# A tower of embedding, attention and gated layer on one core: the second norm's rows turned through device memory and VectorE squares instead of TensorE

## The chip, the core and the metric

The kernel runs on one core of a Trainium2 chip. The metric is the device time of one execution in microseconds (us): 530.08 us, the median of three runs (529.18 to 531.4).

## What is computed

A batch of 64 x 128 = 8,192 tokens, each a row of 256 float32 numbers, goes through three layers:

```
h = table[ids];  h += 0.1 * (h @ W_exp[dom].T) @ W_proj[dom].T   for the token's own domain, if it has one
h += attention(layernorm(h)) @ Wo.T + bo        (16 heads of 16; a token sees only keys 4 positions apart)
h += softmax_max(n @ Wg + bg) * (n @ We + be),  n = layernorm(h)
```

The last line scales one expert's output by the largest of 8 gate probabilities. In the kernel the attention falls apart into groups of 16 tokens, so scores are computed in squares of 32 x 32.

## The kernel before

The tokens are cut into 32 chunks of 256. Every engine runs the same chunks through its own list of small functions. A function that stands in an engine's `step` under `chunk_of(lag)` works, in step n, on chunk n - lag, so one step touches up to a dozen chunks at different depths, and the order of the calls in `step` is that engine's instruction order. Nothing else sets the order: engines meet only by semaphores, and `after(engine, sem, c, back)` waits until chunk c - back has been counted. `LAST_LAG` is 12, so there are 44 steps. The lag numbers of two engines have no common zero; only the waits tie them.

What TensorE (PE) does for one chunk: `turn_base` (four 128 x 128 transposes by matrix product), `spread_domains`, `expert_product`, `token_projection`, `turn_xn1`, `k_product`, `q_product`, `v_product`, `score_product` (16 mask products and 128 small ones), `context_product` (128 small ones), `output_product`, `turn_xn2`, `feed_forward`. Each of the seven large products is 12 matrix products of 128 x 128 by 256 (264 for `feed_forward`), because each operand is split in a rounded high part and a low rest and three of the four products of parts are added. They are written by `features_out` (L897) and `tokens_out` (L910), which also put `idle` no-ops between their two halves: 2 before. `turn` is L882, the scores are L994 and L1003, the context is L1019. In a step PE's order is k, q, context (lag 8), domains, output (9), expert (2), turn_xn1 (5), turn_base (1), token (3), v (6), scores (6), turn_xn2 (10), feed_forward (11).

The path of the second norm, which the change cuts open: `second_residual` on VectorE (DVE, L729) writes h2; `statistics(1)` and `aggregate(1)` (DVE, L689, L701) give mean and variance; `layernorm_scalars(1)` on GpSimd (POOL, L321 to L334) makes scale and shift; `normalise(1)` on ScalarE (ACT, L454) writes xn2, with tokens on partitions; `turn_xn2` on PE puts features on partitions, in a bank of PSUM; `save_xn2_hi` (ACT, L484) rounds it, `save_xn2_lo` (DVE, L677) takes the rest, with one input in PSUM and one in SBUF; `feed_forward` multiplies; the gate's five small steps and `final_residual` (DVE, L801) end the chunk, and `store` (SyncE, SP, L258) writes it out.

Other lines that the steps below touch: `take_max`, `shift_scores`, `sum_probs`, `turn_probs` (DVE, L735, L741, L748, L758, the last a transpose of 32 x 32 squares in 128 x 1024); `save_expert_lo`, `save_ctx_lo`, `add_output_bias` (POOL, L340, L347, L357, each 128 x 512 with two inputs in SBUF); `divide_probs` (POOL, L364); the weights' split (DVE, L601); `gather` (POOL, L302); the 26 no-ops that PE runs first (L1069). PSUM has 8 banks: scores and context share 0 to 3, and every other product's bank is also used by two or three others, which is why PE's functions hold so many waits.

## Time and profile before

| | us |
|---|---|
| median of three runs | 530.08 |
| the profiled execution | 530.35 |
| its span, first to last instruction | 528.5 |
| PE busy (matrix products, ends modelled) | 489.8 |
| DVE busy | 417.0 |
| POOL busy | 335.9 |
| ACT busy | 333.0 |

The span is what the trace shows; 1.85 us of the profiled execution lie outside it. PE's busy time counts overlapping products once. The granted clock of PE is a mean of 0.985 over the span. The four compute engines overlap, so their busy times do not add up to the span.

### The profile page before, as it was taken

How to read it: one execution, taken by the hardware profiler on the slowest of the kernel's cores; microseconds unless marked ns; L12 is line 12 of the kernel's file. 1: busy time of each engine (PE TensorE's matmuls, PEld its weight loads, DVE VectorE, ACT ScalarE, POOL GpSimd, SP SyncE). 2: the span in 40 equal slices, each digit the busy share in tenths (PEclk: the TensorE clock that was granted, in tenths of full speed). 3: DMA queues.
4: the chain of work that ended last, by engine and by line, in shares of the span. 5: the costliest groups of instructions: out<-in, count | busy, mean ns of one | idle time of the engine just before them, and what ended most of it. 6: DMA issues, size and time to landing. Idle time of an engine off the chain costs nothing.

```text
span 528.5 us, 26839 instructions
## 1 busy us (share of the span) xinstructions
PE 489.8 (93%) x11850; PEld 463.2 (88%) x11850; DVE 417.0 (79%) x889; ACT 333.0 (63%) x650; POOL 335.9 (64%) x488
## 2 busy tenths in 40 slices
PE   1989899999999999999999999999999999989783
PEld 1789799999999999999999999999999999889672
DVE  2778678888888887888888888887888888877784
ACT  3366566776677676766676676766766766666441
POOL 5585667776667766677667666666677654543540
PEclk9999899999999999999999999999999999998897
DMA  6010000010111111101111111101111000000011
GB/s 203 25 41 24 24 22 24 24 43 24 43 44 42 45 32 34 43 24 43 43 43 42 34 33 43 43 24 44 43 42 43 24 24 24 24 22 24 24 41 61
DMA packets 14648, 20.50 MB, mean 39 GB/s; under 512 B 2373, under 2 KB 12487, under 8 KB 14535
## 3 DMA queue, kind: packets, MB, share of 16 engines
q1 hardware_dynamic: 11462, 10.36, 5.9%
q0 software_dynamic: 3072, 8.43, 5.8%
q8 instruction: 96, 1.57, 1.2%
q14 instruction: 18, 0.14, 0.1%
HBM read 10.39 MB, written 8.39 MB: 36 GB/s over the span
## 4 chain that ended last, share of the span: by engine, by line
PE 89%; issue 3%; DVE 3%; ACT 2%; POOL 1%; DMA 1%; DVEq 0%; POOLq 0%
PE ps L910 34%; PE ps L897 26%; PE ps L882 9%; PE ps L1019 9%; PE ps L1003 8%; PE ps L994 2%; PE ps L931 1%; DMA row<-table,id_sb 1%; POOL row L302 1%; DVE ln_raw L689 0%; ACT xn L454 0%; DVE base_lo L665 0%; ACT k_slots L503 0%; DVE xn_lo L677 0%; DMA id_sb<-ids 0%
## 5 line engine op out<-in xcount | busy, mean ns | idle before, releaser
L340 POOL TENSOR_TENSOR expert_lo<-expert_t,expert_hi 128x512 fp32r<-128x512 f32 x32 | 41.2, 1287 | 86.8 <-ACT expert_hi L489 86.8
L364 POOL TENSOR_TENSOR attention<-probs,prob_inv 128x1024 f32<-128x1024 f32 x32 | 61.4, 1918 | 34.4 <-DVE prob_inv L753 34.4
L503 ACT ACTIVATE k_slots<-ps,k_bias,const_sb 128x256 f32<-128x256 f32 x128 | 61.7, 563 | 26.4 <-PE ps L897 26.4
L302 POOL DMA_INDIRECT row<-table,id_sb x64 | 64.8, 1013 | 17.3 <-issue 14.5
L454 ACT ACTIVATE xn<-h,ln_shift,ln_rstd 128x256 f32<-128x256 f32 x128 | 69.3, 593 | 0.9 <-POOL ln_shift L334 0.9
L735 DVE TENSOR_REDUCE score_max<-ps 128x32 f32<-128x1024 f32 x32 | 39.2, 1224 | 22.8 <-PE ps L1003 22.7
L1003 PE MATMUL ps<-k_slots,q_t 32*32 32x64 f32 x4096 | 51.4, 224 | 6.0 <-issue 5.9
L748 DVE TENSOR_REDUCE prob_sum<-probs 128x32 f32<-128x1024 f32 x32 | 39.0, 1220 | 20.5 <-ACT probs L523 20.3
L1019 PE MATMUL ps<-probs_t,v_sb 32*32 32x64 f32 x4096 | 48.1, 226 | 7.4 <-issue 4.1
L1003 PEld LDWEIGHTS ps<-k_slots,q_t 32*32 32x32 f32 x4096 | 42.6, 103 | 11.8 <-issue 9.0
L1019 PEld LDWEIGHTS ps<-probs_t,v_sb 32*32 32x32 f32 x4096 | 41.2, 103 | 13.4 <-issue 7.1
L466 ACT ACTIVATE xn_hi<-ps 128x512 fp32r<-128x512 f32 x32 | 19.2, 599 | 48.9 <-PE ps L882 48.9
L324 POOL TENSOR_TENSOR ln_rstd<-ln_var,minus_half 128x2 f32<-128x2 f32 x64 | 45.4, 709 | 5.0
L689 DVE BATCH_NORM_STATS2 ln_raw<-h 128x6 f32<-128x256 f32 x128 | 47.3, 412 | 0.2
L347 POOL TENSOR_TENSOR ctx_lo<-ctx_t,ctx_hi 128x512 fp32r<-128x512 f32 x32 | 41.2, 1288 | 9.5 <-ACT ctx_hi L477 9.5
L518 ACT ACTIVATE v_sb<-ps 128x512 f32<-128x512 f32 x32 | 19.1, 596 | 39.9 <-PE ps L910 39.9
L882 PE MATMUL ps<-const_sb,xn 128*128 128x128 f32 x256 | 40.9, 283 | 3.5 <-ACT xn L454 3.1
L897 PE MATMUL ps<-base_hi,w_exp_hi 128*128 128x256 f32 x128 | 38.6, 302 | 2.9 <-DVE base_lo L665 2.5
L910 PE MATMUL ps<-wf_hi,xn_hi 128*128 128x264 f32 x128 | 39.2, 306 | 2.3 <-issue 2.3
L357 POOL TENSOR_TENSOR h_bo<-h,bo_sb 128x512 f32<-128x512 f32 x32 | 41.0, 1282 | 0.0
L709 DVE SCALAR_TENSOR_TENSOR expert_t<-dom_row,const_sb,ps 128x256 f32<-128x256 f32 x64 | 27.9, 477 | 16.4 <-PE ps L897 16.3
L910 PE MATMUL ps<-wo_hi,ctx_hi 128*128 128x256 f32 x128 | 39.6, 309 | 0.0
(124 smaller groups left out, 1807.3 us busy)
## 6 DMA issues: line engine op xcount, KB each, us to landing
out<-out_sb SPq DMA_DIRECT2D x32, 256.0 KB, 2.9
row<-table,id_sb POOLq DMA_INDIRECT x64, 3.4
out_sb<-w_proj SPq DMA_DIRECT2D x1, 256.0 KB, 2.8
out_sb<-w_exp SPq DMA_DIRECT2D x1, 256.0 KB, 3.0
h<-wo SPq DMA_DIRECT2D x1, 256.0 KB, 2.7
wf_sb<-we SPq DMA_DIRECT2D x1, 256.0 KB, 3.2
h<-wq SPq DMA_DIRECT2D x1, 256.0 KB, 4.1
h<-wk SPq DMA_DIRECT2D x1, 256.0 KB, 4.5
```

The lines of the kernel that those rows point to most:

```text
L302: pool.indirect_dma_start(row[c.quad][:, t, :], None, table, bass.IndirectOffsetOnAxis(id_sb[:, 2 * c.k + t:2 * c.k + t + 1], 0))\
L324: pool.tensor_tensor(L["rstd"][p][:, :], L["var"][p][:, :], minus_half[:, :], ALU.pow)\
L340: pool.tensor_tensor(expert_lo[c.par][:, :, :], expert_t[c.par][:, :, :], expert_hi[c.par][:, :, :].bitcast(FP32), ALU.subtract)\
L364: pool.tensor_tensor(attention[c.par][:, :, :], probs[c.par][:, :, :], prob_inv[c.par][:, :].unsqueeze(2).to_broadcast([128, 32, BLOCK]), ...
L454: last = act.activation(dst[p][:, t, :], src[c.quad][:, t, :], ACT.Identity, scale=L["rstd"][p][:, t:t + 1], bias=L["shift"][p][:, t:t + 1])
L503: last = act.activation(k_slots[c.par][:, a, s, :], ps_k[:, a, :], ACT.Identity, scale=in_slot[:, s:s + 1], bias=k_bias[:, s, a:a + 1])
L689: last = dve.bn_stats(L["raw"][c.par][:, t, :], src[c.quad][:, t, :])
L882: last = pe.transpose(dst[:, a, t * TILE:(t + 1) * TILE], src[:, t, a * 128:(a + 1) * 128], ident)
L897: last = pe.matmul(dst[:, m, :], w[:, a, m * 128:(m + 1) * 128], src[:, a, :], start=(a == 0 and n == 0), stop=(a == HALVES - 1 and n == 2))
L910: last = pe.matmul(dst[:, t, :], src[:, a, t * TILE:(t + 1) * TILE], w[:, a, :], start=(a == 0 and n == 0), stop=(a == HALVES - 1 and n == 2))
L1003: last = pe.matmul(ps_scores[32 * b:32 * b + 32, r, n:n + 2, :], q_t[c.par][rows, a, cols], k_slots[c.par][rows, a, :, cols], start=False, ...
L1019: last = pe.matmul(ps_ctx[32 * r:32 * r + 32, b, :, 32 * n:32 * n + 32], v_sb[c.third][rows, t, 128 * a + 32 * r:128 * a + 32 * r + 32], p ...
```

## The change

The four transposes of xn2 leave PE. Instead SP writes the chunk's xn2 to a scratch tensor in device memory (`xn2_out`, one transfer of 256 rows of 1 KB), waits for it, and reads it back in four transfers (`xn2_in`, each to 32 partitions, 512 pieces of 128 bytes), so that each 32 x 32 square lies in the partitions that it needs after turning; DVE then turns all 16 squares of each 32 partitions in one transpose of 128 x 512 (`turn_xn2`), into SBUF. `save_xn2_hi` and `save_xn2_lo` read that tile instead of PSUM. xn2's lags grow: `feed_forward` goes from lag 11 to 14 on PE, `LAST_LAG` from 12 to 16, h2 gets six buffers. v and the attention output move to other PSUM banks, and with them many waits.

All step orders are new. PE's is domains (lag 1), token (3), feed_forward (14), k (6), context (8), q (6), v (7), expert (1), turn_xn1 (5), turn_base (0), output (9), scores (6), and `add_up_v_bias` now comes ahead of the first `turn_base`. DVE's is take_max and shift_scores (9), first_residual (5), max_gate (16), statistics(1) (12), shift_gate (16), save_xn2_lo (15), sum_gate (16), aggregate(1) (12), sum_probs (9), best_probability (16), invert_sums (9), final_residual (16), add_ctx_odd (10), turn_xn2 (14), statistics(0) (5), turn_probs (9), mask_experts (3), save_xn1_lo (7), second_residual (11), save_base_lo (2), aggregate(0) (5). SP's loads at the start are: ids, w_exp, wf, columns, wo, mask, w_proj, constants, the three of q, k and v, bias rows. The no-ops in each large product are 3 (4 in the expert and token products) instead of 2, and 107 instead of 26 run first.

The core of the diff (comments name the function where only its lines are shown; the step lists and the waits for PSUM banks are left out):

```diff
-LAST_LAG = 12
+LAST_LAG = 16
...
-        self.k, self.par, self.third, self.quad = k, k % 2, k % 3, k % 4
+        self.k, self.par, self.third, self.quad, self.sixth = k, k % 2, k % 3, k % 4, k % 6
...
-        h2 = bufs(4, "h2", [128, 2, DIM])
+        h2 = bufs(6, "h2", [128, 2, DIM])
...
+        xn2_rows = [nc.dram_tensor(f"xn2_rows{p}", (CHUNK, DIM), FP32, kind="Internal").ap() for p in range(2)]
+        xn2_squares = bufs(2, "xn2_squares", [128, HALVES, CHUNK // BLOCK, BLOCK])
+        xn2_t = bufs(2, "xn2_t", [128, HALVES, CHUNK])
...
-        ps_base_t, ps_xn1_t, ps_xn2_t = halves(5), halves(6), halves(4)
+        ps_base_t, ps_xn1_t = halves(5), halves(6)
...
-        ps_k, ps_q, ps_v, ps_attn = halves(5), halves(4), halves(7), halves(5)
+        ps_k, ps_q, ps_v, ps_attn = halves(5), halves(4), halves(5), halves(4)
...
+            def xn2_out(c):
+
+                after(sp, xn2_saved, c)
+                wait_past(sp, squares_in[c.par], 64 * (c.k // 2))
+                sp.dma_start(xn2_rows[c.par].rearrange("(t p) f -> p t f", t=2), xn2[c.par][:, :, :])\
+                  .then_inc(rows_out[c.par], 16)
+
+            def xn2_in(c):
+
+                sp.wait_ge(rows_out[c.par], 16 * (c.k // 2 + 1))
+                after(sp, xn2_turned, c, 2)
+                squares = xn2_rows[c.par].rearrange("(k r) (a j n) -> j r a k n", r=BLOCK, a=HALVES, n=BLOCK)
+                for j in range(4):
+                    sp.dma_start(xn2_squares[c.par][32 * j:32 * j + 32, :, :, :], squares[j])\
+                      .then_inc(squares_in[c.par], 16)
...
# gather, on POOL
+                after(pool, h1_saved, c, 4)
# normalise, on ACT
+                    wait_past(act, rows_out[c.par], 16 * (c.k // 2))
# save_xn2_hi, on ACT
-                act.activation(xn2_hi[c.par][:, :, :], ps_xn2_t, ACT.Copy).then_inc(xn2_hi_saved, 1)
+                act.activation(xn2_hi[c.par][:, :, :], xn2_t[c.par][:, :, :], ACT.Copy).then_inc(xn2_hi_saved, 1)
# save_xn2_lo, on DVE
+                after(dve, xn2_turned, c)
                 after(dve, xn2_hi_saved, c)
-                dve.tensor_tensor(xn2_lo[c.par][:, :, :], ps_xn2_t, xn2_hi[c.par][:, :, :].bitcast(FP32),
+                dve.tensor_tensor(xn2_lo[c.par][:, :, :], xn2_t[c.par][:, :, :], xn2_hi[c.par][:, :, :].bitcast(FP32),
...
+            def turn_xn2(c):
+
+                dve.wait_ge(squares_in[c.par], 64 * (c.k // 2 + 1))
+                dve.transpose(xn2_t[c.par][:, :, :].rearrange("p a n -> p (a n)"),
+                              xn2_squares[c.par][:, :, :, :].rearrange("p a k n -> p (a k n)")).then_inc(xn2_turned, 1)
# on PE
-            def turn_xn2(c):
-
-                after(pe, xn2_saved, c)
-                after(pe, h1_saved, c, -7)
-                after(pe, xn2_lo_saved, c, 1)
-                turn(xn2[c.par], ps_xn2_t, xn2_turned)
...
             def add_up_v_bias(c):
 
+                pe.wait_ge(s_columns, 16)
+                pe.wait_ge(s_wf, 32)
+                pe.wait_ge(s_wo, 16)
...
-            for _ in range(26):
+            for _ in range(107):
                 pe.nop(hint="fill", nofuse=True)
```

## Rows read from the trace of the kernel before

**Rows 1.** The profile page: busy time, share and instructions of each engine.

```profile
PE 489.8 (93%) x11850; PEld 463.2 (88%) x11850; DVE 417.0 (79%) x889; ACT 333.0 (63%) x650; POOL 335.9 (64%) x488
```

**Rows 2.** Busy time by stage, with granted clock, DMA share and GB/s.

```profile
120.00:440.00 320.00, 316.01 (x7921) 301.33 (x7919) 266.94 (x577) 217.21 (x427) 219.69 (x315) 1.00 0.13 37
500.00:528.50 28.50, 17.47 (x240) 16.03 (x239) 17.67 (x54) 9.80 (x21) 8.24 (x15) 0.86 0.16 55
```

**Rows 3.** Waits of PE from 120 to 440 us: in total, times, longest.

```profile
PE ps L1003 <- issue: 3.6, 13, 0.5
```

**Rows 4.** Waits of the whole run, the longest in total.

```profile
POOL expert_lo L340 <- ACT expert_hi L489: 86.8, 30, 5.5
```

**Rows 5.** Timeline of PE: start, duration, what, idle before it.

```profile
154.27 0.33 PE L994 MATMUL ps<-mask_bf,ident_bf 32*32 32x256 bf16 x16
154.39 1.22 PE L1003 MATMUL ps<-k_slots,q_t 32*32 32x64 f32 x96
155.80 0.41 PE L1003 MATMUL ps<-k_slots,q_t 32*32 32x64 f32 x32 [0.19 <-issue]
156.13 0.66 PE L882 MATMUL ps<-const_sb,xn 128*128 128x128 f32 x4
156.54 0.37 PE L910 MATMUL ps<-wf_hi,xn_hi 128*128 128x264 f32 x1
...
259.02 0.33 PE L994 MATMUL ps<-mask_bf,ident_bf 32*32 32x256 bf16 x16
```

**Rows 6.** Groups of like instructions: busy, mean ns of one, idle before.

```profile
L758 DVE STREAM_TRANSPOSE probs_t<-attention 128x1024 f32<-128x1024 f32 x32 | 39.3, 1228 | 0.1
...
L677 DVE TENSOR_TENSOR xn_lo<-ps,xn_hi 128x512 fp32r<-128x512 f32 x32 | 21.8, 681 | 0.0
```

**Rows 7.** DVE's idle time in one step, from its timeline.

```profile
306.12 1.23 DVE L735 TENSOR_REDUCE score_max<-ps 128x32 f32<-128x1024 f32 x1 [0.49 <-PE ps L1003]
308.04 0.17 DVE L770 TENSOR_REDUCE gate_max<-ps 128x2 f32<-128x16 f32 x1 [0.69 <-PE ps L910]
...
312.38 1.22 DVE L748 TENSOR_REDUCE prob_sum<-probs 128x32 f32<-128x1024 f32 x1 [0.50 <-ACT probs L523]
```

**Rows 8.** One subtraction alone and another beside POOL (line L601; timelines).

```profile
L601 DVE TENSOR_TENSOR w_proj_lo<-out_sb,w_proj_hi x1: 685/685/685, 12.8 to 12.8; 128x512 fp32r<-128x512 f32 x1
...
40.94 2.37 DVE L601 TENSOR_TENSOR wf_lo<-wf_sb,wf_hi 128x528 fp32r<-128x528 f32 x1
...
41.45 1.28 POOL L357 TENSOR_TENSOR h_bo<-h,bo_sb 128x512 f32<-128x512 f32 x1
```

**Rows 9.** DMA: whole run; SP's queue up to 12 us; one issue of SP.

```profile
q8 instruction: 96, 1.57, 1.2%
...
out<-out_sb SPq DMA_DIRECT2D x32, 256.0 KB, 2.9
...
q1 hardware_dynamic: 2758, 1.97, 54.0%
...
6.57 0.47 SPq L239 DMA_DIRECT2D h<-wv  x1
```

**Rows 10.** The end: PE's timeline, then the chain of waits.

```profile
511.93 0.28 PE L910 MATMUL ps<-wo_hi,ctx_lo 128*128 128x256 f32 x1
...
518.03 1.49 PE ps L910 x12
...
520.53 1.28 issue
521.81 2.07 PE ps L910 x12
...
525.45 0.39 DVEq L65
```

**Rows 11.** PE's first no-ops, and its first product.

```profile
L1069 PEldq NOP  x26: 13/13/13, 0.8 to 2.7; - x26
...
9.85 1.09 PE L882 MATMUL ps<-const_sb,row 128*128 128x128 f32 x4 [9.85 <-DMA row<-table,id_sb]
```

More of the change, by code:

```diff
@@ L178, in build_lm_tower @@
         out_stored = [sem(f"out_stored{p}") for p in range(2)]
+        rows_out = [sem(f"xn2_rows_out{p}") for p in range(2)]
+        squares_in = [sem(f"xn2_squares_in{p}") for p in range(2)]
         dom_cast, expert_lo_saved, h1_bo_saved, normalised, ctx_lo_saved = (
@@ L286, in step @@
                         load_w_exp(c)
-                if (c := chunk_of(2)) is not None:
+                if (c := chunk_of(16)) is not None:
+                    store(c)
+                if (c := chunk_of(12)) is not None:
+                    xn2_out(c)
+                if (c := chunk_of(0)) is not None:
+                    if c.k == 0:
+                        load_wf(c)
+                    if c.k == 0:
+                        load_columns(c)
+                    if c.k == 0:
+                        load_wo(c)
                     if c.k == 0:
                         load_mask(c)
+                if (c := chunk_of(12)) is not None:
+                    xn2_in(c)
             run_steps(step)
@@ L688, in statistics @@
                 for t in range(2):
[L689 removed]
+                    last = dve.bn_stats(L["raw"][c.par][:, t, :], src[c.quad if w == 0 else c.sixth][:, t, :])
                 last.then_inc(ln_raw[w], 1)
@@ L806, in step @@
             def step(chunk_of):
+                if (c := chunk_of(1)) is not None:
+                    if c.k == 0:
+                        widen_mask(c)
                 if (c := chunk_of(9)) is not None:
+                    take_max(c)
+                    shift_scores(c)
+                if (c := chunk_of(1)) is not None:
+                    if c.k == 0:
+                        fill_vectors(c)
+                if (c := chunk_of(4)) is not None:
+                    if c.k == 0:
+                        split_biases(c)
@@ new lines, in step @@
+                if (c := chunk_of(5)) is not None:
+                    first_residual(c)
+                if (c := chunk_of(16)) is not None:
+                    max_gate(c)
+                if (c := chunk_of(1)) is not None:
+                    if c.k == 0:
+                        split_w_proj(c)
+                if (c := chunk_of(12)) is not None:
+                    statistics(1, c)
+                if (c := chunk_of(16)) is not None:
+                    shift_gate(c)
+                if (c := chunk_of(6)) is not None:
+                    if c.k == 0:
+                        split_qkv(c)
@@ new lines, in step @@
+                if (c := chunk_of(15)) is not None:
+                    save_xn2_lo(c)
+                if (c := chunk_of(16)) is not None:
+                    sum_gate(c)
+                if (c := chunk_of(12)) is not None:
+                    if c.k == 0:
+                        split_wf(c)
+                    aggregate(1, c)
+                if (c := chunk_of(9)) is not None:
+                    sum_probs(c)
+                if (c := chunk_of(16)) is not None:
+                    best_probability(c)
@@ L808, in step @@
+                if (c := chunk_of(9)) is not None:
+                    invert_sums(c)
+                if (c := chunk_of(8)) is not None:
+                    if c.k == 0:
+                        fold_feed_forward_bias(c)
+                if (c := chunk_of(9)) is not None:
+                    if c.k == 0:
+                        split_wo(c)
+                if (c := chunk_of(16)) is not None:
+                    final_residual(c)
+                if (c := chunk_of(10)) is not None:
                     add_ctx_odd(c)
+                if (c := chunk_of(14)) is not None:
+                    turn_xn2(c)
@@ L809, in step @@
+                if (c := chunk_of(5)) is not None:
+                    statistics(0, c)
                 if (c := chunk_of(1)) is not None:
```

283 lines of the change are left out of this document (112 added, 171 removed).

## The prediction

> **What bounds the kernel now.** I read the page first, then the stages, then PE's waits and its timeline. PE is busy for 489.8 of 528.5 us and DVE for 417.0 [rows 1]. A mean over stages says little, so I took the middle, 120 to 440 us: PE is busy for 316.0 of 320, at full granted clock, DVE for 266.9, ACT for 217.2, POOL for 219.7 [rows 2]. In that stretch PE never waits for another engine; its only listed idle time is 3.6 us before the score products, "issue" [rows 3]. POOL on the other hand idles, 86.8 us of it for expert_hi alone [rows 4]. So in the middle the time is PE's instruction stream, and a step takes (259.02 - 154.27) / 7 = 14.96 us [rows 5]. At the end it is otherwise: of the last 28.5 us PE is busy for 17.5 [rows 2], and a chain through all engines sets the time.
>
> **The sum** is made against the profiled execution, 530.35 us, which is 0.27 above the median of 530.08.
>
> *The turns leave PE.* From the first turn of xn2 to the first product of feed_forward are 156.54 - 156.13 = 0.41 us [rows 5]. All 32 go. One lies in the last chain and is counted there; 31 x 0.41 = -12.7 us.
>
> *More no-ops.* Nine more per chunk (23 against 14). The 26 at the start are spaced by (2.7 - 0.8) / 25 = 0.076 us [rows 11]. Inside the large products PE's sequencer runs ahead of the array, since the no-ops of today leave no gap that the list of waits shows [rows 3]: I take 0. Without that cover nine cost 0.68 us a step, 22 us in all. The 107 at the start last until 0.8 + 107 x 0.076 = 8.9 us, and PE's first product waits for the gathered rows until 9.85 [rows 11]: 0, and 1 us at most, because add_up_v_bias now stands there too. That function leaves its later place, so the fill gets it back.
>
> *DVE.* The new turn is half as wide as turn_probs (1.228 us [rows 6]): 0.6 us a step, bounds 0.5 and 1.2. DVE's load in the middle is 266.9 / 320 x 14.96 = 12.5 us a step [rows 2]; it becomes 13.1, of a step of 14.5. Its visible idle time in one step is 0.49 + 0.69 + 0.50 us and more [rows 7], all of it waiting for PE or ACT. The turn fits in.
>
> *save_xn2_lo with both inputs in SBUF.* Today it takes 0.681 us, one input in PSUM [rows 6]. The same subtraction in SBUF takes 0.685 alone, but 2.37 where POOL's 1.28 us addition ran beside it: it ended at 43.31, 0.58 after POOL [rows 8]. The loss is 1.68 us there; the bounds per step are 0 and 1.7. The Trainium skill (SBUF — State Buffer, Who interferes with whom) says that a DVE instruction with two SBUF inputs and a GpSimd instruction that reads SBUF lock each other out for a whole instruction; the trace agrees with its 2.37. DVE has about 1.4 us a step to spare (14.5 - 13.1), so a wait behind one of POOL's 1.28 us operations uses it up but hardly lengthens the step. From my lining up of the orders, save_xn2_lo comes about where POOL does save_expert_lo and save_ctx_lo in a row, so I charge +1 us over the whole run; it is a rival too.
>
> *The trip.* Writing is the same transfer as a store: 2.9 us from issue to landing [rows 9]. Reading is 2,048 pieces of 128 bytes. From above: SP's packets up to 12 us took 0.54 x 16 x 12 / 2,758 = 0.038 us each, most of them far longer than 128 bytes [rows 9], so 2,048 x 0.038 / 16 engines = 4.9 us; from below the store's 2.9 us again. The whole trip is 6 to 9 us. In the middle xn2 is written late in PE's step c + 10 and DVE turns it in step c + 12, over 20 us later: hidden. SP has nothing else but the store, which by then is four chunks older and out. POOL's gather also waits for h1 of four chunks back, which is there a step before.
>
> *The last chain.* Today it runs from the end of the last output product (511.93 + 0.28 = 512.2) to 528.5: 16.3 us [rows 10]. The new one has in addition the write (2.9), three more issues ahead of the last read (0.47 each [rows 9]: 1.4), its landing (2.9, bounds 2 and 5) and the transpose (0.6), and lacks the turn (0.4): +7.4. The 1.28 us of "issue" ahead of the last feed_forward [rows 10] may or may not be there again; I take half off: +6.7.
>
> *Products behind it.* With feed_forward three lags further back, and turn_xn2's waits gone, five feed_forwards instead of three are left when the last output product ends. They fit into the waits of that chain. Two, at 1.49 us [rows 10], leave the busy part: -3.0.
>
> *Fill.* The first chunk needs as many PE steps to reach the k product as before, and the first feed_forward comes later, but PE has the other chunks to work on: 0, bounds -1 and +3.
>
> *Instruction supply.* The gap of 0.19 us at 155.80 sits inside one stream of identical products [rows 5]. Queue q8 brought 1.57 MB in 96 transfers of 1.2% x 16 x 528.5 / 96 = 1.06 us each [rows 9], that is 16 KB, three a step. A step of PE has 740 products and weight loads, 14 no-ops and, by the waits that don't fit on an instruction, 14 more; after the change 732 + 23 + 13. Both are 768, three transfers of 256 instructions, so the borders stay at the same place in each step. Counted on from the gap at 155.80 with the new orders and the 107 no-ops, they fall just behind the start of the context product, just behind its end (inside q) and in the middle of the scores. The context's 256 dense instructions leave the transfer between the first two about as little time as the scores do now, and the small packets of the trip compete with it. Bounds: -3.6 us (all gaps of rows 3 gone) to +0.6 us a step (three late transfers of 0.2). I take +2. The Trainium skill (Runtime: NRT & Kernel Launch, Instruction fetch mechanics) calls the crossing of such a border mostly hidden. By it this term would be -3.6; the trace has 13 gaps in 320 us.
>
> Sum: -12.7 + 1 + 6.7 - 3.0 + 0 + 2 = -6.0, so 524.3 us.
>
> **Rivals.**
>
> *A, DVE becomes the bound.* Each save_xn2_lo loses the full 1.7 us [rows 8] and so pushes DVE to 14.8 us plus what it waits for ACT in the gate, 0.1 to 0.3. The step is then 14.8 to 15.0, nothing is gained in the middle, and the tail's 6.7 - 3.0 is lost: 530.35 + 3.7 = 534. It decides once DVE's extra passes 1.4 us a step. For it: the 2.37 us row. Against: POOL idles a third of the time and only about half of its rest is in wide operations, and one wait ends with one operation of 1.28 us.
>
> *B, instruction supply (the other side).* The trip's 2,304 packets a chunk lengthen the transfers of q8, and PE starves at each border in the dense stretches. The point from which it decides is 8 us more than I charge, 0.25 us a step. At 0.6 us a step over 28 steps: 524.3 - 2 + 17 = 539. For it: gaps exist now, up to 0.5 us [rows 3], with DMA at 0.13 of its capacity [rows 2]. Against: the trip adds only 0.1 to 0.3 to that share.
>
> *C, the trip outlasts its cover.* There are two buffers, so a trip with its turn may take two steps, 29 us. If the strided read took 19 times the store's 2.9 us, 55 us, a chunk would leave every (55 + 2.9) / 2 = 29 us: 32 x 29 = 930 us. The Trainium skill (VectorE: DVE Perf Modes, The three transpose paths) warns that a plain copy which turns by its strides is 19 times slower than the transposing transfer. Here the trip only sorts pieces of 128 bytes and the packets of rows 9 speak for microseconds.
>
> *D, better.* No gap at the borders and a short tail: 530.35 - 12.7 - 3.0 - 3.6 + 4.5 = 515.5.
>
> **How the numbers follow.** Forecast 0.61, A 0.12, B 0.10, C 0.02, D 0.15. What a measurement can tell from no change is about 0.5%, 2.65 us: faster is below 527.4, slower above 532.7. The forecast's own spread is 518 to 530; 0.54 of its 0.61 lie below 527.4, the rest within. D is faster. A is split, half same, half slower. B and C are slower. That gives faster 0.69, same 0.13, slower 0.18. The range leaves out C, half of B and the lower part of D: 514 to 536.
>
> **What the profile would show.** Right: no PE row of line L882 for xn2; PE still without waits for engines in the middle; starts of the mask products 14.5 to 14.6 us apart; DVE's busy share above 0.88 in the middle; save_xn2_lo with a mean above 0.9 us and single ones up to 2; the transpose at 0.6; issue to landing of the write about 2.9 and of each read 2 to 5; q8 again 96 or 97 transfers; the stretch from the last output product to the end 21 to 24 us. Wrong: PE rows that wait for DVE in the middle (A); "issue" before context or q products over 10 us in all (B); turn_xn2 waiting for a DMA in the middle (C).

## The result

The changed kernel takes 538.26 us (median of 4 runs, 535.4 to 540.76), the kernel before 530.74 in the same comparison (529.18 to 534.5): 1.0164 times as long, interval 1.0118 to 1.0209. The whole interval lies above 1, so the change made the kernel slower; the time is outside the forecast's range on the upper side, 14.0 us over the forecast of 524.3. The profiled execution took 539.09 us, its span 536.9 us, at a mean clock of 0.976.

The page of the profile after, its line of TensorE (PE) and of the other engines against [rows 1], and its DMA lines against [rows 9]:

```profile
PE 485.3 (90%) x11722; PEld 454.0 (85%) x11722; DVE 438.7 (82%) x921; ACT 335.6 (63%) x650; POOL 342.7 (64%) x488
...
q1 hardware_dynamic: 87750, 27.15, 20.4%
q0 software_dynamic: 3072, 8.43, 5.8%
q8 instruction: 96, 1.57, 1.2%
...
xn_rows<-xn SPq DMA_DIRECT2D x32, 256.0 KB, 3.8
```

PE has 128 products less and is busy for 4.5 us less, and the span is 8.4 us longer. So PE idles more, or is slower. The stages say where. First the middle, all engines, columns as in [rows 2]:

```profile
120.00:440.00 320.00, 313.10 (x7751) 297.40 (x7752) 280.92 (x588) 218.77 (x425) 224.85 (x317) 0.99 0.28 70
```

And three short stretches ahead of it, of PE alone:

```profile
102.00:108.00 6.00, 4.92 (x146) 0.75 0.22 35
120.00:126.00 6.00, 5.25 (x40) 0.72 0.08 14
138.00:144.00 6.00, 5.98 (x37) 0.72 0.11 25
```

In the middle PE is busy for 313.1 of 320 us where it was busy for 316.0 [rows 2], though it has less to do. In three short stretches ahead of it the mean granted clock is 0.72 to 0.75, which at the two levels of 1.2 and 2.4 GHz is half clock for about half of each. The waits of PE, first from 95 to 150 us, then from 120 to 440 us (compare [rows 3]):

```profile
PE ps L1058 <- issue: 2.6, 2, 1.6
PE ps L937 <- issue: 1.9, 1, 1.9
PE ps L950 <- issue: 0.7, 1, 0.7
```

```profile
PE ps L937 <- issue: 6.1, 13, 1.9
PE ps L1058 <- issue: 1.6, 1, 1.6
```

The first fence is the earlier stretch, the second the later one. No other engine is named in them. The waits sit in the context product (L1058) and at the head of the q product (L937), where before they sat in the scores.

To compare stages I took from each stretch what its products need back to back at full clock (0.12 us for one of 128x256, 1.4 us for the 128 of a context, and so on, from undisturbed rows). What is left is loss, each figure from the one profiled execution of its kernel:

| loss of PE, us | 0 to 80 | 80 to 150 | 150 to 440 | 440 to the end | all | products need |
|---|---|---|---|---|---|---|
| before | 26.7 | 2.2 | 7.8 | 23.9 | 60.6 | 467.8 |
| after | 25.9 | 13.0 | 12.7 | 30.8 | 82.5 | 454.4 |

The products need 13.4 us less, as the forecast had it, and 21.9 us of loss come on top: 10.8 in steps 9 to 13, 4.9 in the middle, 6.9 at the end, less 0.8 at the start. The windows are fixed in time, so a faster kernel comes to its end earlier within them; the sums are exact, the borders between stages are not.

### The profile page after: what moved, and what is told of

It reads as the page before. It is cut to its first block, busy times and chain, and to the rows that moved or that the text cites. A ratio compares the mean times of both kernels' runs of the same rounds, so it can differ in the third digit from the quotient of the medians.

```text
span 536.9 us, 27270 instructions
## 1 busy us (share of the span) xinstructions
PE 485.3 (90%) x11722; PEld 454.0 (85%) x11722; DVE 438.7 (82%) x921; ACT 335.6 (63%) x650; POOL 342.7 (64%) x488
## 4 chain that ended last, share of the span: by engine, by line
PE 83%; issue 5%; DVE 3%; DMA 3%; POOL 2%; SPq 2%; ACT 1%; DVEq 0%; POOLq 0%
PE ps L950 32%; PE ps L937 27%; PE ps L1041 8%; PE ps L1058 8%; PE ps L922 5%; PE ps L1032 2%; DMA xn_rows<-xn 1%; SPq L280 1%; PE ps L971 1%; DMA h<-wo 1%; POOL row L330 1%; DMA row<-table,id_sb 1%; POOL expert_lo L369 0%; DMA xn_squares<-xn_rows 0%; DVE score_max L773 0%
## 5 line engine op out<-in xcount | busy, mean ns | idle before, releaser
L1058 PE MATMUL ps<-probs_t,v_sb 32*32 32x64 f32 x4096 | 48.6, 225 | 4.8 <-issue 3.4
L376 POOL TENSOR_TENSOR ctx_lo<-ctx_t,ctx_hi 128x512 fp32r<-128x512 f32 x32 | 48.8, 1524 | 4.9 <-ACT ctx_hi L508 4.9
L1058 PEld LDWEIGHTS ps<-probs_t,v_sb 32*32 32x32 f32 x4096 | 41.7, 103 | 11.0 <-issue 5.1
L1041 PEld LDWEIGHTS ps<-k_slots,q_t 32*32 32x32 f32 x4096 | 44.4, 103 | 7.2 <-issue 5.0
L542 ACT ACTIVATE q_t<-ps,q_bias,q_scale 128x256 f32<-128x256 f32 x64 | 32.7, 563 | 28.0 <-PE ps L937 27.8
L937 PE MATMUL ps<-xn_hi,wq_hi 128*128 128x256 f32 x128 | 41.8, 327 | 6.2 <-issue 6.1
L554 ACT ACTIVATE probs<-probs 128x1024 f32<-128x1024 f32 x32 | 33.8, 1055 | 18.5 <-DVE probs L779 18.5
L796 DVE STREAM_TRANSPOSE probs_t<-attention 128x1024 f32<-128x1024 f32 x32 | 39.7, 1240 | 4.7 <-POOL attention L394 3.2
L937 PE MATMUL ps<-base_hi,w_exp_hi 128*128 128x256 f32 x128 | 36.7, 287 | 4.6 <-DVE base_lo L696 4.6
```

The source lines that it names most:

```text
L376: pool.tensor_tensor(ctx_lo[c.par][:, :, :].rearrange("p a (t b q) -> p (a t) b q", t=2, b=BLOCKS), ctx_t[c.par][:, :, :].rearrange("p b ( ...
L937: last = pe.matmul(dst[:, m, :], w[:, a, m * 128:(m + 1) * 128], src[:, a, :], start=(a == 0 and n == 0), stop=(a == HALVES - 1 and n == 2))
L1041: last = pe.matmul(ps_scores[32 * b:32 * b + 32, r, n:n + 2, :], q_t[c.par][rows, a, cols], k_slots[c.par][rows, a, :, cols], start=False, ...
L1058: last = pe.matmul(ps_ctx[32 * r:32 * r + 32, b, :, 32 * n:32 * n + 32], v_sb[c.third][rows, t, 128 * a + 32 * r:128 * a + 32 * r + 32], p ...
```

## Two places of the loss in the trace after

**The borders of instruction fetches.** PE's timeline in a context product ahead of the steady steps (start, duration, what, idle before it):

```profile
118.77 0.43 PE L1058 MATMUL ps<-probs_t,v_sb 32*32 32x64 f32 x12
120.75 0.33 PE L1058 MATMUL ps<-probs_t,v_sb 32*32 32x64 f32 x11 [1.55 <-issue]
121.01 0.39 PE L937 MATMUL ps<-xn_hi,wq_hi 128*128 128x256 f32 x1
...
121.71 0.28 PE L937 MATMUL ps<-xn_hi,wq_lo 128*128 128x256 f32 x1
...
122.08 0.41 PE L937 MATMUL ps<-xn_hi,wq_lo 128*128 128x256 f32 x1
122.30 0.42 PE L937 MATMUL ps<-xn_hi,wq_hi 128*128 128x256 f32 x1
122.51 0.41 PE L937 MATMUL ps<-xn_lo,wq_hi 128*128 128x256 f32 x1
```

And the same place in a steady step:

```profile
240.34 1.48 PE L1058 MATMUL ps<-probs_t,v_sb 32*32 32x64 f32 x128
241.74 0.39 PE L937 MATMUL ps<-xn_hi,wq_hi 128*128 128x256 f32 x1
241.97 0.28 PE L937 MATMUL ps<-xn_lo,wq_hi 128*128 128x256 f32 x1
242.09 0.28 PE L937 MATMUL ps<-xn_hi,wq_lo 128*128 128x256 f32 x1
242.33 0.39 PE L937 MATMUL ps<-xn_hi,wq_hi 128*128 128x256 f32 x1
```

Between two products of one and the same instruction group PE stands still for 1.55 us; from 122.08 on the products start 0.21 us apart instead of 0.12, that is at half clock, for 3.4 us. Three such stalls of over 1 us, at 104.19, 120.75 and 138.02, were each followed by 3.4 us of half clock. Not every stall of that length is: behind the one of 1.16 us at 491.24 the clock stayed full, and so it did in two of the runs below (e1_lock, 1.84 us at 65.78; e4_long, 1.35 us at 120.73). In the steady step no gap is marked, yet the q products start 0.23, 0.12 and 0.24 us apart: small holes that no list of waits shows. The border foretold "just behind its end (inside q)" is at the second of them. The first, behind the first q product, is not the border's: a_shift and a_mid, whose borders lie elsewhere, have it too, with 0.22. Counted in instructions, the marked stalls inside the score and context products stand whole multiples of 256 apart, to within one instruction, from the first to the drain, in both kernels and in every run below.

Why steps 9 to 13 fare worse, the prediction had not seen. It counted 768 instructions in a *steady* step. Steps 9 to 13, before feed_forward starts, have 739 in the changed kernel. So from step to step the borders walk on by 29 places, straight through the context product, where 256 instructions pass in 1.4 us. Before, feed_forward started in step 11, and the walk was short.

**The tail.** The chain of waits at the end, from SyncE's (SP's) part for the last chunks on (start, duration, what):

```profile
505.90 2.64 DMA xn_rows<-xn
...
511.90 2.58 DMA xn_rows<-xn
...
517.88 0.62 SPq L265
...
518.60 2.57 DMA xn_rows<-xn
...
523.14 2.58 DMA xn_squares<-xn_rows
525.72 0.03 issue
525.74 0.72 DVE xn_t L749
...
526.49 0.64 ACT xn_hi L515
...
527.22 0.70 DVE xn_lo L709
527.92 1.39 issue
529.31 2.99 PE ps L950 x12
```

The last output product ends at 509.5, so the tail is 27.4 us, where it was 16.3 before and 23.0 foretold. Term by term against the chain of before [rows 10]: the last chunk's rows start for memory 9.1 us behind that product instead of the 5.2 us after which its turn began, because SP is still busy with the chunk before (5.9 to 6.7 us for each: write, landing, four reads, store); the trip and its turn are 518.60 to 526.46, 7.9 us, where 7.8 were foretold; the two halves 1.5 instead of 0.6; the last feed_forward 2.99 instead of 2.07. Off the chain are the 1.9 us that the feed_forward of the chunk before and its gate took there.

The 1.39 us of "issue" is no fetch. DVE's timeline shows the final sum of the chunk before, on which feed_forward's bank waits:

```profile
522.84 0.88 DVE L839 SCALAR_TENSOR_TENSOR out_sb<-ps,gate_best,h 128x256 f32<-128x256 f32 x2
...
528.23 0.88 DVE L839 SCALAR_TENSOR_TENSOR out_sb<-ps,gate_best,h 128x256 f32<-128x256 f32 x2
```

They end at 523.72 and 529.11; PE's products start at 523.92 and 529.31, both 0.20 later. The chain of waits names no releaser for a wait on several semaphores here, and calls it issue.

That SP is on the chain is not so in every kernel with this tail. In e1_lock, e2_lock_shift, a_shift, a_mid and e4_long, whose tails are as long (27.0 to 28.2 us), the chain of the last 20 us runs through the feed_forwards, each waiting for the final sum of the chunk before. The two limits are of nearly the same length.

## The experiments

Ratios are to the kernel before, run on the same chip in the same comparison. "Tail" is the time from the end of the last output product to the end of the span; "middle" is the loss of 150 to 440 us, in the one profiled execution of each; an empty cell was not worked out. a_shift, a_mid, e1_lock, e2_lock_shift and e4_long are edits of the kernel after, those with b of the kernel before. All others are e2_lock_shift with the edit that is told.

| run | ratio (interval) | 80 to 150 | middle | tail |
|---|---|---|---|---|
| before | 1 | 2.2 | 7.8 | 16.3 |
| after | 1.0164 (1.0118 to 1.0209) | 13.0 | 12.7 | 27.4 |
| e1_lock | 1.0118 (1.0080 to 1.0157) | 6.2 | 15.3 | 27.6 |
| e2_lock_shift | 0.9952 (0.9909 to 0.9996) | 4.1 | 7.6 | 27.0 |
| e3_sp | 0.9940 (0.9911 to 0.9969) | 4.3 | 5.9 | 28.4 |
| e4_long | 1.0109 (1.0077 to 1.0141) | | | 28.2 |
| b1_shift | 0.9997 (0.9949 to 1.0045) | 2.6 | 8.5 | 16.1 |
| e5_lag13 | 0.9946 (0.9908 to 0.9984) | 3.4 | 6.0 | 26.6 |
| e6_double | 1.0261 (1.0174 to 1.0349) | 3.6 | 14.4 | 28.2 |
| e7_warm | 0.9902 (0.9864 to 0.9939) | 4.5 | 6.1 | 27.2 |
| a_shift | 0.9975 (0.9945 to 1.0005) | 9.4 | 5.1 | 28.2 |
| f1_tail | 0.9900 (0.9856 to 0.9943) | 4.0 | 5.6 | 26.4 |
| f2_tail_dve | 0.9987 (0.9961 to 1.0013) | 5.3 | 9.1 | 28.4 |
| b2_warm | 1.0053 (1.0024 to 1.0082) | 2.2 | 10.6 | 18.7 |
| b3_dense | 1.0329 (1.0262 to 1.0396) | 2.8 | 10.9 | 15.9 |
| a_mid | 0.9987 (0.9947 to 1.0027) | 10.1 | 5.8 | 27.9 |
| g1_short | 1.5451 (1.5323 to 1.5580) | | | |
| h1_act | 0.9921 (0.9892 to 0.9950) | 4.4 | 5.8 | 29.5 |
| h2_act_warm | 0.9866 (0.9827 to 0.9905) | 4.4 | 6.6 | 25.5 |

### The borders

e1_lock adds no-ops to PE's stream until each step from 9 to 13 has 768 instructions, and in steps 1 to 5 to keep the count of the whole a multiple of 256:

```diff
+            WARM = {1: 22, 2: 22, 3: 22, 4: 22, 5: 22}
+            PADS = {9: 30, 10: 29, 11: 29, 12: 29, 13: 29}
...
+            def pad(part):
+                n = PADS.get(at[0], 0)
+                for _ in range(n * (part + 1) // 6 - n * part // 6):
+                    pe.nop(hint="fill", nofuse=True)
```

> The changed kernel with no-ops only: 29 or 30 more in each of PE's steps 9 to 13, which lack feed_forward, so that these steps too hold 768 instructions, and 22 in each of steps 1 to 5 while PE waits; the borders of 256 then lie in steps 9 to 13 where they lie in all later ones. Theory 1 (the 10.8 us lost between 80 and 150 us come from borders that walk through the dense stretches, and from the half clock after each stall): about 8 to 10 us faster than the changed kernel, 528 to 530 us, no half clock between 100 and 150 us, no gap over 0.6 us there. Theory 2 (the trip's packets slow all transfers of instructions): unchanged, 538. Theory 3 (DVE or the chain through the other engines sets these steps): unchanged or slower, since no-ops only add.

The loss of 80 to 150 us fell from 13.0 to 6.2 and no half clock is left there, so the walk is what caused it. But the whole came only 0.5% down, with intervals that overlap. Before 80 us 2.8 us were lost anew: the 22 no-ops in each of steps 1 to 5, which end by 44 us, moved the borders behind them by 110 instructions, and at one of them, in the first context product, PE now stalled for 1.84 us (at 65.78). The steady steps lost 2.6 us more, with their borders in the same places; why stays open.

e2_lock_shift is the same with the borders 48 instructions later:

```diff
-            for _ in range(107):
+            for _ in range(59):
```

> As the run with steps 9 to 13 filled up, but 48 no-ops fewer at the start, so that every border of 256 lies 48 instructions later in the work: about 64 instructions into the context product, 62 behind its end and 188 into the scores, instead of 16, 14 behind its end and 140. Theory 1: each border then has 3.5 us or more of work ahead of the next, the q product falls from a mean of 1.98 to 1.5 us, a step to 14.4 us, and the run is 5 to 8 us faster than with the filled steps alone: 521 to 525 us. Theory 2: the gaps go where the borders go, their sum in the middle stays at 4 us or more and the time does not change. Theory 3: unchanged.

This one number brought 1.7%, about 9 us, against e1_lock. The middle's loss went from 15.3 to 7.6. (The profiled execution of e2_lock_shift, 527.04 us, is 2.7 us faster than its median, so what its stages show is a little too good.)

e4_long leaves the borders and makes the reads coarser: 2 KB rows in the place of 128-byte pieces. The squares then hold other data, and the last layer works on those.

> The changed kernel with the four reads in rows of 2 KB instead of pieces of 128 bytes: xn2 is not sorted into squares, so the last layer works on wrongly ordered data; all else, the count of transfers, bytes, waits and instructions, is the same. Theory 1: the gaps stay where they are and the time falls by 0 to 3 us against the changed kernel. Theory 2 (the 2,048 small packets a chunk delay the instructions): the gaps before q and context go, and the time falls by 10 us or more, to 528 or below.

The stalls stayed: 11 before the q products in the middle where the kernel after has 12, and the one at 120.7 us again, with 1.35 us where it was 1.55. One transfer of q8 took 1.07 us on average in the middle here, 1.07 in the kernel after and 1.11 in the kernel before. So the many small packets don't slow the instruction fetches, and the contention of rival B is refuted at the size that it needed: the time is 0.5% below that of the kernel after, with intervals that overlap. One thing was better from 80 to 150 us: the three stalls were 0.6, 1.4 and 1.4 us long instead of 1.1, 1.6 and 1.9, and no half clock followed them (mean granted clock 1.00 there, 0.93 in the kernel after). Whether the small packets made that difference, one profile of each can't tell.

b1_shift shifts the borders of the kernel before:

```diff
-            for _ in range(26):
+            for _ in range(71):
```

> The kernel before, with 71 instead of 26 no-ops at the head of TensorE's stream, so that each 256-instruction border comes 45 instructions later: in a steady step at context, just behind q and in the middle of the scores instead of the places where the stalls of the trace stand. Theory 1 (what the borders cost depends on where in the step they fall): the loss of TensorE in the middle 290 us falls from 7.8 us to 2 to 4, the whole comes 4 to 7 us below the kernel before, at about 525 where that takes 531. Rival (the gain of the shifted version of the changed kernel came from something else than the border's place): within 1.5 us of the kernel before.

The time didn't move, against the theory. Its stalls did, with the border, 45 instructions toward the head of the scores, and there were 10 in the middle, of 0.2 to 0.5 us, in the place of 11. The kernel before was on no bad place and found no better one here.

a_shift is the changed kernel with 59 no-ops for 107, and nothing else.

> The changed kernel with nothing edited but the count of no-ops at the head of TensorE's stream, 59 instead of 107, so every border comes 48 instructions later; steps 9 to 13 still have 739 instructions. Theory 1 (the border's place in the steady steps costs 5 to 8 us, the walk of steps 9 to 13 costs about as much again, wherever it starts): it comes out between the changed kernel and the one locked and shifted, 0.6 to 1.4 per cent below the changed kernel, at about 0.999 to 1.008 of the kernel before. Theory 2 (the place alone did it, the lock did nothing): it equals the locked and shifted one, 0.991 to 0.999 of the kernel before. Rival (it takes both): 1.009 to 1.02.

```profile
156.43 0.33 PE L1032 MATMUL ps<-mask_bf,ident_bf 32*32 32x256 bf16 x16
...
242.49 0.33 PE L1032 MATMUL ps<-mask_bf,ident_bf 32*32 32x256 bf16 x16
```

```profile
160.78 0.33 PE L1032 MATMUL ps<-mask_bf,ident_bf 32*32 32x256 bf16 x16
...
248.76 0.33 PE L1032 MATMUL ps<-mask_bf,ident_bf 32*32 32x256 bf16 x16
```

These are the mask products of a_shift, then of the kernel after, each time six steps apart: 14.34 and 14.66 us a step, before 14.96. Over all steps from 150 to 415 us the means are 14.35 and 14.81. From 1.0164 to 0.9975 is 1.9%, about 10 us, for the place of the borders alone. The time of the 48 no-ops themselves is not in it: PE's first transposes start at 10.20 us instead of 12.40, but by 80 us the lead is down to 0.1. Locking the walk on top (e2_lock_shift) brought 0.2%, which is less than the intervals can tell.

a_mid takes 83 no-ops.

> The changed kernel with 83 no-ops, half way between its own 107 and the 59 of the shifted one: borders at 40 of context, 10 of v and 164 of the scores. Theory (a border stalls where its fetch leaves under 2.45 us ahead of it; behind context and all of q that is 1.2 us of context and 2 us of other products, so nothing or little): as the shifted one, 0.994 to 1.002 of the kernel before. Rival (the cost falls evenly with the shift): half way, 1.005 to 1.009.

It lies with a_shift, not half way. The cost has a step: of the three places tried, only the one in q, directly behind the context, costs something in the steady steps.

b3_dense puts two borders of the kernel before into each score product, with 242 no-ops.

> The kernel before with 242 instead of 26 no-ops at the head of TensorE's stream and nothing else: in each steady step two borders fall into the 144 score products, 256 instructions apart, so a whole block lies in products that run at 11 ns. Theory (the cost of the borders belongs to the place, not to the change: what the changed kernel paid in its steps 9 to 13 this one pays in all): a stall of 1 to 1.9 us in each of 21 or more steps, with a slower clock behind the longer ones, TensorE's loss in the middle 290 us up from 8 us to 25 to 80, the whole 20 to 90 us over the kernel before. Rival (the kernel before is insensitive to the place, as the shift by 45 showed, and what hurt the changed kernel is its new order or its transfers): within 5 us of the kernel before.

```profile
PE ps L1003 <- issue: 5.2, 10, 0.7
```

That is PE's list of waits from 150 to 440 us. It is slower by 3.3%, but by another road than expected: the loss of the middle rose by 3 us only, not by 17 or more. Of the 20.7 us of its span 9.5 are lost in the first 80 us (its 242 no-ops end when the gathered rows have long been there, and the first product starts at 18.7 instead of 9.9), and 7.5 from 440 us on, where borders stall for 1.7, 1.9, 2.0 and 2.3 us. So a block that lies wholly in dense products is not enough for a long stall in each step. In all kernels with stalls the resumption came 2.2 to 3.2 us behind the start of the fetch of q8 ahead of it; what makes a fetch start when it does I could not read out. Which places are bad I can say only for the orders that ran.

### What bounds the steps, and what a turn costs

e6_double turns xn1 twice and takes eight no-ops out for it.

> The changed kernel with borders locked and shifted (529.8 us), with the four transposes of xn1 done twice; eight of the step's no-ops make room, so a step still has 768 instructions. Theory (TensorE bounds the steady state, a group of four transposes costs what my sum took, 0.41 us): the steps grow by 0.41 us and the whole by 32 times that, 13 us, to 541 to 545. Rival (VectorE, at 82 per cent, or the handing over between engines has become the bound, so that TensorE has slack): under 5 us, to 530 to 535. Between the two: TensorE is the bound only in a part of the steps.

```profile
155.45 0.33 PE L1036 MATMUL ps<-mask_bf,ident_bf 32*32 32x256 bf16 x16
...
247.19 0.33 PE L1036 MATMUL ps<-mask_bf,ident_bf 32*32 32x256 bf16 x16
247.31 0.99 PE L1045 MATMUL ps<-k_slots,q_t 32*32 32x64 f32 x74
248.68 0.77 PE L1045 MATMUL ps<-k_slots,q_t 32*32 32x64 f32 x54 [0.39 <-issue]
```

The step is (247.19 - 155.45) / 6 = 15.29 us against 14.37 of e2_lock_shift. Of the 0.92 us 0.41 are what four transposes take in the rows of before [rows 5]; 0.3 on average is a new stall in the scores, up to 0.7 long and listed in 14 of the 19 steps of the middle, since the edit shifted the orders against the borders by eight; 0.2 stay open. PE is the bound with no slack, as the prediction had it, and an experiment that changes an order by eight instructions is not clean of the borders: the 16 us in all are over the foretold 13, and more than the turns.

### The tail

e3_sp reads the squares one step later than it writes the rows.

```diff
-                if (c := chunk_of(12)) is not None:
+                if (c := chunk_of(13)) is not None:
                     xn2_in(c)
```

> As the run with the borders moved, and SyncE issues the four reads of a chunk one step later, behind the write of the next chunk, instead of waiting 2.6 us for the write of the same chunk. Theory of the tail (SyncE is serial there: write, wait for its landing, four issues of 0.63 us, store, 6.6 us a chunk): the distance of the last writes falls from 6.6 to about 4 to 5 us and the time from the last output product to the end from 27.4 to 21 to 24 us; in all 3 to 6 us faster than the run with the borders moved. Rival (the tail is set by PE's feed_forward behind out_saved and by the cold clock): under 1 us.

Tail 28.4: nothing gained. The chain runs through the feed_forwards at half clock (2.7 to 3.0 us), xn2_lo, and the wait of 1.39 us for the final sum, as it did in e2_lock_shift already; SP's queue was not what bounded that one.

e5_lag13 takes feed_forward and all that hangs on it one step earlier, four rounds in the tail instead of five.

> The changed kernel with borders locked and shifted (529.8 us), and feed_forward with all that hangs on it one step earlier (lag 13 instead of 14). Theory (behind the last tokens_out each feed_forward costs a whole round of about 4.5 to 5 us, since its bank waits for the residual sum of the one before): four rounds are left behind the last w_proj product instead of five, the tail falls from 27 us to 22 to 23.5, and the whole comes 3.5 to 5 us below, at 525 to 526. Rival (the tail is set by the trip of the last chunk, or the trip no longer fits into the shorter lag): tail 26 to 28 us and the whole within 1.5 us, or later by a wait in every step, above 545.

Tail 26.6: the four rounds took 5.7 to 7.0 us each, now with SP's queue on the chain.

e7_warm keeps PE at work between the last feed_forwards:

```diff
...
+                if c.k >= 28:
+                    for n in range(16):
+                        pe.matmul(ps[:, 0, 0:256], parts_of["wk"][0][:, 0, 0:128], parts_of["wk"][0][:, 1, :],
+                                  start=True, stop=True)
```

> The changed kernel with borders locked and shifted (529.8 us), and 16 products of 128x256 with no use, ahead of the waits of the last four feed_forwards. Theory 1 (in the tail each feed_forward runs at half clock, 2.7 to 3.0 us instead of 1.5, because TensorE idled 2.4 to 3.1 us before it): the last feed_forwards take 1.5 to 1.7 us, the tail falls from 27 us to 21 to 24, the whole by 3 to 6 us. Theory 2 (other engines set the rounds and the slow clock is covered): within 1.5 us. A loss of up to 2 us is possible where the added products outlast the wait.

The ratio fell by 0.5%, with intervals that overlap; the tail stayed at 27.2, the last products still took 2.67, and the chain went over to SP's queue.

f1_tail is e3_sp and e7_warm together; f2_tail_dve also puts VectorE's xn2_lo ahead of the gate; b2_warm is the kernel before with the 16 products.

> The changed kernel, locked and shifted, with both edits of the tail at once: SyncE reads the squares one step after it wrote the rows, and 16 products with no use stand ahead of each of the last four feed_forwards. Theory (two chains of nearly the same length set the tail, the rounds of feed_forward at half clock, 5.1 to 5.5 us each, and SyncE's write, landing and four reads of each chunk, 6.6 us each; each edit alone met the other): the time behind the last w_proj product falls from 27 us to 20 to 23, the whole to 4 to 6 us below the locked and shifted kernel, 0.984 to 0.989 of the kernel before. Rival (a third thing, as VectorE's order, holds the rounds): no more than the warm clock alone gave, 0.990.

> As the one with both edits of the tail, and VectorE subtracts xn2_lo of a chunk ahead of the gate's maximum of the chunk before instead of behind its shift. Theory (in each round of the tail the next feed_forward waits 1.39 us behind xn2_lo for the gate and the final sum of the chunk before, which stand behind it on VectorE; ahead of the gate it lies beside TensorE's product): 0.5 to 0.7 us less in each of four rounds, 2 to 3 us in all. Rival (VectorE then waits in every step for the high half from ScalarE, and the gate comes later): the same or up to 5 us more.

> The kernel before, with the same 16 products with no use ahead of its last four feed_forwards, which ran at half clock too. If the warm clock is what a tail gains: 1 to 4 us less than the kernel before, 0.993 to 0.998 of it; rival (there the wait for the transpose sets the rounds): within 0.2 per cent. It is the fair partner of the changed kernel with a mended tail.

f1_tail equals e7_warm: its reads of chunk 30 stood behind the write of chunk 31, which left at 504.5, and its chain runs through that. f2_tail_dve lost 4.6 us against f1_tail. In its place ahead of the gate, xn2_lo meets another operation of POOL, and here is its row for 150 to 440 us:

```profile
L709 DVE TENSOR_TENSOR xn_lo<-xn_t,xn_hi 128x512 fp32r<-128x512 f32 x20 | 28.1, 1406 | 0.0
L376 POOL TENSOR_TENSOR ctx_lo<-ctx_t,ctx_hi 128x512 fp32r<-128x512 f32 x20 | 25.8, 1288 | 0.0
```

It takes 1.41 us, and POOL's ctx_lo is back at the 1.29 of before: the lock of the shared port, turned round against VectorE, and the step grew from 14.4 to 14.55. This is rival A's mechanism, at 0.7 us of VectorE's time a step and not 1.7, made by an order and not by the change. In b2_warm PE itself was on the chain, turning xn2, and the added products of 1.9 us lay on the path: slower, and the tail 2.4 us longer. The same addition helps where PE waits and hurts where it is waited for.

g1_short is e5_lag13 with both edits.

> The changed kernel, locked and shifted, with all three edits of the tail at once: feed_forward at lag 13, the reads of the squares one step behind the write of the rows, and the 16 products with no use ahead of each of the last four feed_forwards. Alone or two at a time these left the stretch behind the last w_proj product at 26.4 to 28.4 us. Theory (three chains of nearly equal length stood there, the rounds, SyncE's queue, and the slow clock): with all three gone it is four rounds of 4.1 to 5 us and the gate, 21 to 24 us, and the whole is 0.978 to 0.986 of the kernel before. Rival 1 (the last chunk's own latency, layer norm, write, reads, transpose, halves, 24 us and more, is the floor): 24 to 27 us, 0.985 to 0.991. Rival 2 (the reads then land too late for VectorE's transpose in every step): steps of over 14.6 us and a loss, 1.0 or above.

The waits of the whole run begin with

```profile
DVE xn_t L749 <- DMA xn_squares<-xn_rows: 313.3, 32, 11.5
```

VectorE waits 9.8 us in each step. The reads of a chunk stood behind the write of the next, this waited for that chunk's layer norm on VectorE's queue, and VectorE stood waiting for the reads: the trip, hidden in every other kernel here, came onto the path of each step, 25 us long. Rival 2 was right, and its price was far larger than its "1.0 or above".

h1_act lets ScalarE (ACT) issue the last five writes, right behind the layer norm; h2_act_warm has the 16 products too.

```diff
                     normalise(1, c)
+                    if c.k >= 27:
+                        after(act, xn2_saved, c)
+                        wait_past(act, squares_in[c.par], 64 * (c.k // 2))
+                        act.dma_start(xn2_rows[c.par].rearrange("(t p) f -> p t f", t=2), xn2[c.par][:, :, :])\
+                           .then_inc(rows_out[c.par], 16)
```

> The changed kernel, locked and shifted; the last five chunks' rows are written by a transfer that ScalarE issues right behind its layer norm, not by SyncE. Theory (behind the last w_proj product SyncE serves one chunk in 6.0 to 6.7 us, write, landing, four reads and store, and so the last chunk's rows leave 9.1 us behind that product instead of 5.2): the write leaves 5 to 7 us behind it, and the stretch falls from 27 to 24 to 25.5 us, where the rounds of feed_forward at half clock allow it. Rival (those rounds, 5.1 to 5.5 us, are the floor as long as the clock is slow): 26.5 to 28 us and nothing gained.

> The same with the 16 products with no use ahead of each of the last four feed_forwards. Theory (with SyncE's queue and the slow clock both gone, the stretch is the last chunk's own path, some 5.5 + 7.9 + 1.5 + 1.4 + 1.7 + 4.6): 22 to 24 us, the whole 0.982 to 0.987 of the kernel before. Rival (VectorE's order or the pipeline's steps hold it whatever SyncE does): 26 to 27.5 us, 0.989 to 0.992.

h1_act: rounds of 5.0 to 5.4 us at half clock, and nothing gained, so its rival holds, with a tail of 29.5 that is longer than it gave. h2_act_warm, from its chain:

```profile
512.07 1.91 PE ps L1085 x16
513.98 0.52 issue
514.50 1.70 PE ps L956 x12
516.20 1.91 PE ps L1085 x16
518.11 0.51 issue
518.62 1.71 PE ps L956 x12
```

Each feed_forward takes 1.7 us, a round 4.1, and SP is off the chain. The tail is 25.5, between the 22 to 24 of the theory and the 26 to 27.5 of the rival: the added products are now half of the round. Two limits of nearly one length stood in the tail, SP's queue and the rounds at half clock, and an edit of one showed the other. What the floor is without the added products is not settled.

h2_act_warm has the lowest ratio of all (median 527.53 us), 1.3% below the kernel before and 3% below the changed one; f1_tail's interval overlaps it.

## Why the prediction was wrong, point by point

*Instruction supply, "I take +2"*: this is the step that failed most. The places foretold were right, and so were 768 instructions and 96 fetches. Its size was off: in the place of 2 us PE lost 15.7 us more than before from 80 to 440 us (10.8 + 4.9), and the place of the borders alone is worth about 10 us (after against a_shift). With the borders in a good place the time is 0.9975 x 530.35 = 529.0, 4.7 us over the forecast; most of those are the tail's. Two parts of it were missing. The 768 hold for steady steps, not for steps 9 to 13 with 739, where the borders walk through the context; and a stall can be 1.9 us and bring 3.4 us of half clock with it, not 0.2. The bound from the rows of before ("three late transfers of 0.2") came from borders that happened to lie well. Rival B had the right sign and about the right time, 539, by a wrong cause: e4_long took the small packets' part away, and the stalls and nearly all of the time stayed. Its condition, over 10 us of "issue" before context or q products, was not met either: the marked waits there are 6.5 + 3.4 us in the whole run, the rest is unmarked holes and the slow clock.

The Trainium skill (Runtime: NRT & Kernel Launch, Instruction fetch mechanics) calls the crossing of such a border mostly hidden. By that the shift of 48 no-ops would change nothing; it changed 1.9%. In this kernel, whose products pass 256 instructions in as little as 1.4 us, the measurement decides against the rule.

*"Products behind it: -3.0"*: wrong. The five feed_forwards do not fit into the waits of the last chain: each waits for the final sum of the one before, and that makes a chain of its own, as long as the one through SP. In the kernel after SP's was the longer, in e2_lock_shift and a_shift this one.

*The last chain, +6.7*: the trip was sized right (7.9 against 7.8). Left out was that "SP has nothing else but the store" does not hold once the chunks follow each other at 6 us: SP's service of the chunk before adds 3.9. The half of the 1.28 us that was taken off came again: it was a semaphore wait, now 1.39. The write, foretold to land in 2.9 us, did so in 2.6 here; its median over the whole run is 3.8, hidden.

*Right*: the turns (13.4 us of work gone with all 32, where the sum had 12.7 for 31); a step of 14.5 us was foretold, 14.34 came where the borders lie well, 14.66 to 14.81 where not. PE is the bound in the middle and VectorE is not. No-ops inside the step cost nothing that a step shows. The 107 at the start were priced at 1 us at most and held PE's first transposes back by 2.5 (12.40 against 9.85), behind the bias products that now stand there, but the fill gave it back: the loss up to 80 us is 25.9 against 26.7. The trip is hidden in the middle; the transpose takes 0.70 us (0.6 foretold, bounds 0.5 and 1.2).

*The shared port*, +1: save_xn2_lo has a mean of 0.75 us in the middle, single ones up to 1.8, less than the mark of 0.9. Here is its row from 120 to 440 us, and POOL's ctx_lo on the page:

```profile
L709 DVE TENSOR_TENSOR xn_lo<-xn_t,xn_hi 128x512 fp32r<-128x512 f32 x21 | 15.8, 755 | 0.0
```

```profile
L376 POOL TENSOR_TENSOR ctx_lo<-ctx_t,ctx_hi 128x512 fp32r<-128x512 f32 x32 | 48.8, 1524 | 4.9 <-ACT ctx_hi L508 4.9
```

ctx_lo took 1.29 us before. POOL bore more of it than VectorE and has the time, so rival A did not come. The Trainium skill (SBUF — State Buffer, Who interferes with whom) has the two locking each other out; f2_tail_dve shows that the order within the step chooses who pays. The change as such, on good places, is worth a quarter of a per cent (a_shift, interval up to no change), since its tail of 27 to 28 us, 11 to 12 longer than before, gives back most of what the steps gain.

## To carry to other kernels

Before judging a reordering of a dense TensorE stream, shift it by some tens of no-ops, and look for "issue" in the middle of a group of like products: a count that keeps the steady step at a multiple of the block says nothing about the steps of the fill. A queue that is idle in the steady state may be the bound in the drain, where chunks follow at another pace: price each queue's whole service of one chunk there. Where an edit of the tail gains nothing, look which chain took its place before calling the theory dead; two of equal length need both edits.

## What the runs showed of the hardware that was not expected

- A stall at a border lasted up to 2.4 us (e5_lag13, 485.59; 2.1 in a_shift, 105.23). The three of over 1 us between 100 and 140 us in the kernel after were each followed by 3.4 us with products 0.21 instead of 0.12 us apart; others of 1.2 to 1.8 us were not.
- From the start of the fetch to the resumption 2.2 to 3.2 us passed, of which the transfer is 1.07 on average. Three are fetched in each step, and most cost nothing that shows.
- Reads in pieces of 128 bytes, 256 KB of them, landed 2.6 us behind the last issue, no later than the write of 1 KB rows beside it; one issue took SP 0.63 us, not 0.47, and single ones up to 1.7. With rows of 2 KB (e4_long) an issue took 0.42, single ones up to 1.8.
